# Reordering the queues of a four-batch decoder layer: final norm, expert halves, adjacency transposes and opening banks

## What was changed

- The final norm of batch `b` (`moments`, `normed_to`) and `with_bias` move from the end of batch `b`'s experts to head 0 of batch `b+1`; the output goes out of `xn` by SyncE.
- Splitting the hidden values of an expert moves from DVE to ACT (`oh`) and POOL (`ol`). `expert_out` takes chunks 0 to 2 for all tiles, then chunk 3. `project_out` takes heads 0 and 1, then head 2 for two tiles, and head 2 for the other two after `weigh_values`.
- The adjacency transposes of the next batch move from ahead of `expert_out(0)` to behind `expert_in(1)`; `gated` moves from head 2 to head 3, so the tail loads and, behind them in SyncE's queue, `Wo` are issued later. The factor `gam` goes into the first multiply.
- Search rounds are spread anew: one instead of two ahead of each `normalise`; batch 0's attention holds 77 rounds instead of 72, and the 8 that stood in the opening go.
- In the opening, products use four banks up to `j` 31 (two before); DVE makes the first mixed input; loads are reordered over two queues; `EXPS_AT`, mixer out (34 to 39) and adjacency (36 to 42) come later, and the transposes of `xn` stand behind the last product.

```diff
-EXPS_AT = (12, 18, 24, 30)
+EXPS_AT = (12, 19, 26, 33)
+MIXER_OUT_AT, ADJACENCY_AT = 39, 42
+def rounds(b, g):
+    if b + 1 == B:
+        return 0, (0,) * GH, (0,) * GH
+    if b == 0:
+        return 3, (1, 1, 1, 1), (2 if g == 0 else 5, 3, 3, 2)
+    return 3, (1, 1, 1, 1), (0 if g == 0 else 4, 2, 2, 1)
+def product_bank(j):
+    return (4, 5, 0, 1)[j % 4] if j < 32 else 4 + j % 2
...
-                if j == 32:
-                    load_tail(0)
+                if j == 37:
+                    load_tail(0)
...
+            def hidden_lo(b, e):
+                for i in range(C):
+                    pool.wait_ge(s_hh, 16 * b + 4 * e + i + 1)
+                    tt(ol[:, i, :], of[:, i % 2, :], oh[:, i, :], ALU.subtract).then_inc(s_hs, 1)
...
                         A(of[:, i % 2, :], ps[:, PJ + i, :], ACT.Gelu,
                           bias=col("be1", 4 * e + i)).then_inc(s_gel, 1)
+                        act.drain()
+                        nc.scalar.copy(oh[:, i, :], of[:, i % 2, :]).then_inc(s_hh, 1)
...
-            search(1, 8)
             dve.wait_ge(s_simo, 16 * B)
             split_normed(0, 0)
-            for i in range(4):
-                dve.wait_ge(s_kst[i], 16 * PRODUCTS // 4)
-            with_bias()
...
-                START, BEFORE, AFTER = (2, (2, 2, 2, 2), (2, 2, 2, 2) if b == 0 else (2, 0, 0, 2)) if more else (
-                    0, (0,) * 4, (0,) * 4)
...
+                        if hh == g == 0 and b > 0:
+                            moments(h)
                         if more and hh == 0:
                             sums(4 * k + g)
-                        if more and hh == 2:
+                        if hh == g == 0:
+                            if b > 0:
+                                normed_to(("out", b - 1), h, fo).then_inc(s_fin, 1)
+                                v.drain()
...
+                            with_bias()
+                        if more and hh == 3:
                             gated(4 * k + g)
...
                 if more:
+                    search(k, SEARCHES - searched[k])
+                    threshold(k)
+                    adjacency(k)
                     layer_norm(("x1", k), x1, x1)
+                add_expert(0)
+                if b + 2 < B:
+                    search(b + 2, 4)
+                if more:
                     symmetric(k)
+                add_expert(1)
                 if more:
                     layer_norm(("x2", k), x2, x2, s_x2)
                     layer_norm(("xn", k), x2, xn, s_xn)
+                if b + 2 < B:
+                    search(b + 2, 4)
+                add_expert(2)
+                if b + 2 < B:
+                    search(b + 2, 8)
                 if more:
                     split_normed(k, 0)
-                add_expert(3, b + 2, in_out)
...
-                layer_norm(("out", b), h, fo).then_inc(s_fin, 1)
-                if more:
-                    v.drain()
-                    with_bias()
+                if b + 2 < B:
+                    search(b + 2, 4)
+                add_expert(3)
+            layer_norm(("out", B - 1), h, fo).then_inc(s_fin, 1)
...
-                if j >= 2:
-                    pe.wait_ge(s_kev, j - 1)
+                if j >= 4:
+                    pe.wait_ge(s_kev, j - 1 if j >= 34 else j - 3)
...
+                            pe.wait_ge(s_Os, n + 1)
+                            project_out((0, 1), range(TC))
                             pe.wait_ge(s_Os, n + 2)
-                            project_out(G)
+                            project_out((2,), (0, 1))
                         transpose_probs(n)
                         weigh_values(G, n, hh)
+                    project_out((2,), (2, 3))
...
-                    pe.wait_ge(s_hs, 16 * b + 4 * e + 8)
                     for t in range(TC):
                         pe.wait_ge(s_ye, 20 * b + 4 * e + t + 5)
                         rows = slice(t * P, (t + 1) * P)
-                        product(ps[:, SA + t, :], [(oh[:, i, rows], ol[:, i, rows], wh[:, slot, i, :],
-                                                    wl[:, slot, i, :]) for i in range(C)]).then_inc(s_y, 1)
+                        for i in range(C - 1):
+                            if t == 0:
+                                pe.wait_ge(s_hs, 16 * b + 4 * e + i + 5)
+                            product(ps[:, SA + t, :], [(oh[:, i, rows], ol[:, i, rows], wh[:, slot, i, :],
+                                                        wl[:, slot, i, :])], first=i == 0, last=False)
+                    pe.wait_ge(s_hs, 16 * b + 4 * e + 8)
+                    for t in range(TC):
+                        rows = slice(t * P, (t + 1) * P)
+                        product(ps[:, SA + t, :], [(oh[:, C - 1, rows], ol[:, C - 1, rows], wh[:, slot, C - 1, :],
+                                                    wl[:, slot, C - 1, :])], first=False).then_inc(s_y, 1)
...
-                if more:
-                    pe.wait_ge(s_gel, 16 * b + 8)
-                    transposed_adjacency(b + 1)
                 expert_out(0)
                 for e in range(1, E):
                     expert_in(e)
+                    if more and e == 1:
+                        pe.wait_ge(s_gel, 16 * b + 12)
+                        transposed_adjacency(b + 1)
```

More of the change, by code:

```diff
@@ L189, in decoder @@
         s_vec = sem("vec_in")
+        s_wqk = sem("wqk_in")
+        s_mix0 = sem("mix0")
         s_const = sem("const_in")
@@ L239, in decoder @@
         s_Os = sem("Os")
+        s_hh = sem("hh")
         s_hs = sem("hs")
@@ L326, in _ @@
                     k = 2 + j // 12
-                    sp.wait_ge(s_sh2, 12 * (k - 1))
+                    sp.wait_ge(s_sh2, 12 * (k - 1) - 4)
+                    sp.wait_ge(s_mix0, 4)
                     sp.dma_start(xT[k % 2], dram["xT"][k]).then_inc(s_xT[k % 2], 16)
@@ L330, in _ @@
                     store_sim(1 + j // 12)
-                if j in (9, 15, 21, 27):
-                    load_chain((9, 15, 21, 27).index(j))
+                if j in (9, 16, 23, 30):
+                    load_chain((9, 16, 23, 30).index(j))
                 if j == 28:
@@ L354, in _, with store_out @@
             store_split(2)
+            def store_out(b):
+                sp.wait_ge(s_fin, b + 1)
+                sp.dma_start(out[b], fo).then_inc(s_out, 16)
             def load_set(b, st_, i):
@@ L384, in _ @@
                 for g in range(1, NG):
-                    for i in range(3):
+                    load_set(b, g, 0)
+                    if b > 0 and g == 1:
+                        store_out(b - 1)
+                    for i in range(1, 3):
                         load_set(b, g, i)
@@ L406, in _ @@
                     store_split(MATS - 1)
+            store_out(B - 1)
+            sp.wait_ge(s_out, 16 * B)
         @block.gpsimd
@@ L453, in head_lo @@
                 tt(ol[:, hh, :], of[:, hh % 2, :], oh[:, hh, :], ALU.subtract).then_inc(s_Os, 1)
-            for u in range(12):
+            def hidden_lo(b, e):
+                for i in range(C):
+                    pool.wait_ge(s_hh, 16 * b + 4 * e + i + 1)
+                    tt(ol[:, i, :], of[:, i % 2, :], oh[:, i, :], ALU.subtract).then_inc(s_hs, 1)
+            for u in range(4, 8):
                 mix(u)
             for j in range(PRODUCTS):
-                if j >= 4 and j + 8 < PRODUCTS:
+                if j + 8 < PRODUCTS:
                     mix(j + 8)
@@ L465, in _ @@
                     weight_lo(u // 2, (u % 2,))
-                if j == 36:
+                if j == 41:
                     root(("x1", 0))
-                if j == 40:
-                    root(("x2", 0))
-                    root(("xn", 0))
+            root(("x2", 0))
+            root(("xn", 0))
             weight_lo(3)
@@ L488, in _ @@
                         ev_products(4 * b + 4 + g)
+                    if b > 0 and g == 0:
+                        root(("out", b - 1))
                     if b == 0:
@@ L504, in _ @@
                     weight_lo(19)
-                    weight_lo(20)
-                if more:
[L507 to L510, removed]
-                if more:
[L512 to L517, removed]
+                for e in range(E):
+                    hidden_lo(b, e)
+                    if b == 0 and e < 2:
+                        weight_lo(20 + 2 * e)
+                    if more and e < 3:
+                        root((("x1", "x2", "xn")[e], b + 1))
+                    if b == 0 and e < 2:
+                        weight_lo(21 + 2 * e)
+            root(("out", B - 1))
         @block.scalar
@@ L521, in _ @@
             A = nc.scalar.activation
-            for m in range(3):
-                act.dma_start(W[m], dram["W"][m]).then_inc(s_W[m], 16)
-            act.wait_ge(s_vec, 32)
+            act.dma_start(vec[:, :], dram["vec"]).then_inc(s_vec, 16)
+            act.dma_start(W[0], dram["W"][0]).then_inc(s_W[0], 16)
+            act.wait_ge(s_vec, 16)
```

(89 more changed lines are left out.)

52 lines of the change are left out of this document (18 added, 34 removed).

## The program it belongs to

```python
# 1: time mix, B=4, T=512, H=512
k, v = (x*mk + shifted*(1-mk)) @ Wk, (x*mv + shifted*(1-mv)) @ Wv
r = sigmoid((x*mr + shifted*(1-mr)) @ Wr)
x = layernorm(x + (r * wkv(time_decay, time_first, k, v)) @ Wo)   # wkv: scan over T
# 2: adjacency
sim = (ctx @ Wq.T) @ (ctx @ Wk.T).T / (sqrt(32) * 4)
threshold = top_k(sim, 153)[0][:, :, -1:]
A = sigmoid(sim) * (sim >= threshold)
x = layernorm(x + (1 - gamma) * x + gamma * (A + A.T) * 0.5)
# 3: attention and experts
h = x + attention(layernorm(x))            # rope, causal softmax, wo, bo
c = top-2 weights of softmax(layernorm(h) @ w_gate)
m = sum_e c[e] * (gelu(layernorm(h) @ we1[e] + be1[e]) @ we2[e] + be2[e])
x = layernorm(x + (h + m))                 # "out" below
```

## Where the time went without the edit

| | |
|---|---|
| median of 3 runs | 2135.33 us (2134.05 to 2137.12) |
| the profiled execution's own time | 2134.51 us |
| its span | 2132.3 us |
| PE busy | 1829.9 us (86%) |
| DVE busy | 1509.6 us (71%) |
| ACT busy | 822.2 us (39%) |
| POOL busy | 593.4 us (28%) |
| largest group of PE: L1084, L1085 and L1086, `ps<-xh,w`, 768 each | 303.4, 299.3, 299.1 us |
| the search on DVE: L73 and L75, 320 each | 220.8 and 216.4 us |
| of PE's waits for the probabilities (L1142): between 276 and 817 us, batch 0 | 49.4 us, 15 times |
| load of `Wo` (`qk<-in_W`), issue to landing | 11.3 us |

### Its profile

One profiled execution on the slowest core, in us unless ns is written; L12 is line 12 of the kernel. 1 busy time (PEld: TensorE's weight loads), 2 busy tenths in 40 slices (PEclk: granted clock), 3 DMA queues, 4 the chain that ended last, 5 costly groups with the idle time before them and its releaser, 6 DMA issues.

```text
span 2132.3 us, 21860 instructions
## 1 busy us (share of the span) xinstructions
PE 1829.9 (86%) x7392; PEld 1307.4 (61%) x7392; DVE 1509.6 (71%) x2815; ACT 822.2 (39%) x1622; POOL 593.4 (28%) x409
## 2 busy tenths in 40 slices
PE   5977877878887698999998889999988989999787
PEld 2433455665654476767765667776756767767565
DVE  4888868879786988787786889778866543434433
ACT  4654244545352214355441125544521153444210
POOL 2545235545452312333230013323400021212000
PEclk9998999999989799999998999999998999999999
DMA  5334445333426452332352443233243422332340
GB/s 199 133 109 157 158 169 192 119 133 119 179 99 250 149 221 100 134 133 79 140 214 77 168 162 134 79 134 145 102 164 135 183 104 111 119 118 79 119 156 21
DMA packets 36951, 293.01 MB, mean 137 GB/s; under 512 B 4452, under 2 KB 4836, under 8 KB 19944
## 3 DMA queue, kind: packets, MB, share of 16 engines
q1 hardware_dynamic: 35832, 284.29, 35.9%
q10 hardware_dynamic: 1008, 7.34, 0.8%
HBM read 217.16 MB, written 74.45 MB: 137 GB/s over the span
## 4 chain that ended last, share of the span: by engine, by line
PE 39%; issue 8%; DVE 8%; ACT 5%; DVEq 5%; POOL 1%; ACTq 0%; POOLq 0%
PE ps L1084 8%; PE ps L1085 8%; PE ps L1086 8%; PE ps L1125 5%; PE ps L1157 4%; DVE qk L777 2%; DVEq L76 1%; PE ps L1076 1%; PE ps L1221 1%; DVEq L74 1%; DVE PrPT L791 1%; DVE nmax L783 1%; DVEq L775 1%; DVE m L73 1%; ACT PrPT L610 1%
## 5 line engine op out<-in xcount | busy, mean ns | idle before, releaser
L1084 PE MATMUL ps<-xh,w 128*128 128x512 f32 x768 | 303.4, 395 | 5.6 <-ACT rc L704 2.7
L1085 PE MATMUL ps<-xl,w 128*128 128x512 f32 x768 | 299.3, 390 | 0.0
L1086 PE MATMUL ps<-xh,w 128*128 128x512 f32 x768 | 299.1, 389 | 0.0
L439 POOL TENSOR_TENSOR sh<-sh,rope 128x512 f32<-128x512 f32 x128 | 170.0, 1329 | 301.1 <-ACT sh L602 301.0
L73 DVE MAX8 m<-tk 128x8 f32<-128x512 f32 x320 | 220.8, 690 | 31.0 <-ACT simst L557 18.1
L1084 PE MATMUL ps<-w,oh 128*128 128x512 f32 x448 | 183.2, 409 | 45.2 <-issue 45.1
L75 DVE MATCH_REPLACE8 tk<-m,tk 128x512 f32<-128x512 f32 x320 | 216.4, 676 | 0.9 <-issue 0.9
L1125 PE MATMUL ps<-qk 128*128 128x128 f32 (+3 forms) x512 | 181.2, 475 | 31.4 <-DVE qk L777 30.8
L610 ACT ACTIVATE PrPT<-ps,nmax 128x128 f32<-128x128 f32 (+3 forms) x256 | 132.2, 525 | 165.8 <-DVE nmax L783 165.1
L1157 PE MATMUL ps<-PrPT,Vg 128*128 128x512 f32 (+3 forms) x512 | 165.6, 469 | 26.9 <-ACT PrPT L614 23.0
L601 ACT ACTIVATE sh<-ps,vec 64x512 f32<-64x512 f32 x128 | 87.7, 685 | 250.3 <-PE ps L1086 186.0
(11 more groups left out here) (163 smaller groups left out, 3563.1 us busy)
## 6 DMA issues: line engine op xcount, KB each, us to landing
w<-w_scratch SPq DMA_DIRECT2D x72, 2048.0 KB, 8.1
w_scratch<-w SPq DMA_DIRECT2D x24, 2048.0 KB, 10.1
ws<-in_wset SPq DMA_DIRECT2D x48, 512.0 KB, 4.7
kvr_scratch<-h SPq DMA_DIRECT2D x48, 256.0 KB, 2.1
wkv<-kvr_scratch SPq DMA_DIRECT2D x16, 768.0 KB, 6.4
qk<-in_W SPq DMA_DIRECT2D x4, 1024.0 KB, 11.3
sim_scratch<-simst SPq DMA_DIRECT2D x4, 1024.0 KB, 4.7
wkv<-in_x SPq DMA_DIRECT2D x4, 1024.0 KB, 7.3
```

The source lines that it names most:

```text
L439: tt(sh[:, a, :], sh[:, a, :], rope[:, 1, :], ALU.mult).then_inc(s_rs, 1)
L1084: mm(dst, ah, bh, start=start, stop=False, skip_group_check=True)
L1085: mm(dst, ah, bl, start=False, stop=False, skip_group_check=True)
L1086: ins = mm(dst, al, bh, start=False, stop=stop, skip_group_check=True)
```

## A guess before measuring

PE was taken to set the pace, busy 1829.9 of 2132.3 us with about 300 us of waits. Terms 38 + 9 + 14 + 18 + 5 + 20 - 9 = 95 us took 2135 to 2040 us, 8 times in 10 between 2005 and 2080.

## On the chip

The edit saved 3.8% of the run time.

The changed kernel took 2054.71 us (median of 4 runs, 2051.55 to 2057.57), the kernel before 2136.22 us on the same chip: 81.5 us less, ratio 0.9618 with a 95% interval of 0.9597 to 0.9639.

The account below looks back on a forecast made before the run.

Parts of the forecast that it names:

- Experts: the last hidden chunk behind 36 matmuls: Expert stages: PE's 45.2 us idle ahead of products from `oh` is covered by chunks 0 to 2 first; about 38 us gained.
- Adjacency transposes behind the second expert's products: Expert stages: the adjacency transposes no longer wait 14.3 us; about 9 us gained.
- Group ends: part of head 2's output projection as filler: Each group's end: six matmuls fill PE's 1.5 us wait for `oh`, 24.5 us in all, where DVE doesn't set the pace; 14 us.
- First scores: the final norm and the bias out of their way: Batches' first scores: waits of 30.8 us, mostly for final norm and bias ahead of the rotations; 18 us gained.
- Probabilities: Attention: waits of 66.1 us, 49.4 in batch 0 with DVE nearly full; fewer rounds ahead of `normalise` help, added rounds offset; 5 us gained.
- Opening: four banks and later places: Opening: 9.00 us stall and part of 9.50 us ahead of mixer out go; attention starts about 255, not 276.45 us; 20 us.
- `Wo` issued behind the tail loads: Attention: `Wo`, behind tail loads that wait for `gated` in head 3, may come about 3 us late in three batches; 9 us lost.

## Afterwards

### Why the prediction was right in sum and wrong in its parts

The forecast was 2040 us, 2005 to 2080, from a sum of 95 us gained; 2054.7 us and 81.5 us were measured. That the sum came so near is partly luck. For the expert stages 47 us were forecast and 45 measured, but for the opening 20 and 34, and for attention with its waits 28 and 3.5: two errors of 14 and 24 us stand against each other. The main cause of the outcome: the expert stages became 45.0 us shorter and the opening 33.9 us, while attention gained only 3.5 us in all. Taking the last hidden chunk of an expert last is worth 25 us (with all four chunks awaited again the kernel took 2080.0 us), and the later places in the opening are worth 21 us (with them back it took 2076.1 us). What kept the gain from being 121 us is one order in VectorE's queue, which the change itself turned round: with the search rounds ahead of the sums in head 0 again the kernel took 2012.5 us, against 2133.7 us for the kernel before on that chip.

Point by point:

- **Experts: the last hidden chunk behind 36 matmuls, 38 us expected.** The mechanism was right, and the term a little small: PE's idle time ahead of the products from `oh` fell from 45.2 to 2.5 us, by 42.7. Undoing this order alone made the expert stages 34.2 us longer and the kernel 25.3 us slower. The other 11 us of these stages' 45 go to the rest of the change, the split's leaving VectorE above all as far as the traces tell (the longest wait for the split fell from 10.70 to 4.9 us with it); no run tried that by itself.
- **Adjacency transposes behind the second expert's products, 9 us expected.** The waits fell from 14.3 to 11.0 us only. In batches 1 and 2 they are 0.84 us, in batch 0 they grew from 5.30 to 9.29 us. There ScalarE's queue, after, has casts of batch 0's raw weights ahead of the gelus that free the banks, and they wait for their loads: the last two casts wait 6.82 and 2.25 us, and the first gelu starts only at 669.01 us, after the second of them (from 668.06 us). The waits of ScalarE for these loads in batch 0 grew from 20.1 to 59.4 us; what of the change did that is open.
- **Group ends: part of head 2's output projection as filler, 14 us expected.** Mis-sized: the waits went from 24.5 to 0.7 us, but with head 2 taken whole again, and the waits back, the kernel was only 4.5 us slower (2059.2 us), and that is hardly clear of the noise.
- **First scores: the final norm and the bias out of their way, 18 us expected.** The waits fell from 30.8 to 8.0 us; with the norm and the bias back at the end of the experts they were 32.1 us again, and the time 8.3 us longer (2063.0 us), not clear of the noise. The term counted the wait and not what VectorE has to do of it a head later: in batches 1 and 2 PE waits 5.0 us each for the probabilities behind the norm in its new place, and these two waits went when the norm went back.
- **Probabilities, 5 us gained expected, batch 0 taken for the place where VectorE is nearly full.** This is the step that failed. VectorE was no fuller there than elsewhere: in the kernel before it was busy for 303.1 of 379.5 us in batch 0 and for 263.4 of 321.3 us in batch 1. Batch 0's attention gained 22.3 us, and batches 1 and 2 lost 15.5 and 16.2 us, of which 4.28 and 3.85 are the wait for `Wo`. In three groups of each of these two batches the search of four rounds stands behind sums that wait for ScalarE and GpSimd (3.44 + 1.10 us in one of them); the maxima of head 1 come late, PE waits about 5 us (with the one behind the final norm 20.8 us in batch 1, 8.3 before), and then works at the lower clock for a while (granted clock 0.53 for 6.4 us). Swapping the two lines took the waits in batch 1 to 7.2 us and 42.3 us off the kernel. The forecast counted rounds and not what stood ahead of them in the queue.
- **Copies of the transposed probabilities, no term in the sum.** PE's waits for them grew from 23.0 to 54.8 us, 22 us of that in batch 0, where ScalarE makes the copies behind casts of raw weights, and some of these wait for their loads (14.8 us of PE's waits stand behind such a cast). What that costs the kernel wasn't tried.
- **Opening: four banks and later places, 20 us expected.** 33.9 us measured. The reason given first, four banks, was wrong: with two banks the kernel took 2053.7 us, the same. The places carry 24 us: VectorE's scans let mixer out start at 186 to 187 us in either order, and with the later place PE has five more products behind it by then, so attention starts at 242.5 instead of 266.6 us (the kernel took 2076.1 us with the earlier places). The remaining 10 us are about as much as the first product comes earlier (17.1 instead of 25.6 us, 8.5 us), but that one leads to the other is argued, not shown; the new order of loads and the first mixed input on VectorE weren't tried alone.
- **`Wo` issued behind the tail loads, 9 us lost expected.** PE waits 1.99, 4.28 and 3.85 us, 10.1 in all; what of it the span pays wasn't tried.

The Trainium skill, page "TensorE: Matmul & The Clock Gate", section "Architectural detail: the array is 16× 32×32, not 1× 128×128", says that ScalarE and VectorE take their queues strictly first in, first out. The trace agrees: VectorE stood idle for 3.44 us at the sum with four rounds ready behind it.

### What to carry to other kernels

Filler work is work that nothing needs soon, such as the search rounds here. Count what stands ahead of it in its own queue: filler belongs ahead of an operation that will wait for another engine, where it covers the wait, and behind it it only delays the next operation that others need. The sum of an engine's waits by cause is no estimate of a gain: here twice about 24 us of waits came back, for 4.5 and for 8.3 us of time, where 14 and 15 us of waits, with the stretches at the lower clock behind them, were worth 20 us in a stage each. Work that waits for a load, as the casts of raw weights did on ScalarE, holds up everything behind it in the same way. Where a long chain on one engine sets a date, as the scans did for mixer out, give the other engine all the independent work ahead of that date, and leave double buffers alone until a wait shows that they are short.

### What the runs showed of the hardware

A pause of TensorE can cost more than its length: after the wait of 5.06 us the granted clock was 0.53 for 6.4 us, and over the attention of batch 1 the same 1312 matmuls were busy for 300.2 us, and for 293.4 us with the waits for the probabilities cut from 20.8 to 7.2 us. The subtraction of a 128x512 tile took 0.69 us on VectorE and 1.29 us on GpSimd, and the expert stages came out shorter even so (505.6 against 516.5 us, with all four chunks awaited at once in both). Four more rounds inside an attention stage didn't keep it from becoming shorter: with the rounds ahead of the sums, and the other moves of the change, batches 1 and 2 took 312.6 and 312.7 us up to the wait for `Wo`, less than the 321 us of before.
